# Joint output scales for a pair of statistics, mix ahead of the down product, mixing matrices loaded three quads ahead

### What is the reference?

```python
def cond(x, conditions, weights):          # x (128, 32, 256), weights (200, 32, 32)
    return jnp.einsum('bct,bcd->bdt', x, weights[conditions])

def act_quant(x):
    scale = 127.0 / jnp.clip(jnp.max(jnp.abs(x), axis=-1, keepdims=True), 1e-5)
    return jnp.clip(jnp.round(x * scale), -128.0, 127.0) / scale

def weight_quant(w):
    scale = 1.0 / jnp.clip(jnp.mean(jnp.abs(w)), 1e-5)
    return jnp.clip(jnp.round(w * scale), -1.0, 1.0) / scale

def bitlinear(x, w):
    return jnp.einsum('bsd,hd->bsh', act_quant(x), weight_quant(w))

# w1 (1024, 256), w2 (256, 1024)
out = x + bitlinear(gelu(bitlinear(cond(x, conditions, weights), w1)), w2)
```

### What does the change do?

The scales are held in four groups of four columns: two for a pair of y and two for the two tiles of g whose scales are made in the same stretch. One `tensor_tensor` (`out_scales`) makes the output scales of a pair and of two tiles; before, each tile had an `o_scale` and each pair an `h_scale` operation. In the loop VectorE takes a pair's maximum, step and inverse ahead of the result and the maximum of the tile; the step is two operations of one column. TensorE's order in a step is up, (mix), down, turn. ScalarE rounds a pair at the end of an even step, behind the copy of the turned tile, and no longer in an odd step ahead of it. Eight tiles' matrices are gathered directly (six before), the last two behind the gather of whole samples; the scratch tensor is stored in one DMA. The loads of a quad's matrices and of its x are issued three quads ahead, and results are stored by the quad except at the end. The diff, cut to its core:

```diff
@@ -55,9 +55,10 @@
     QUADS = TILES // QUAD
     DK, HK = D // P, H // P
     HALF = 512
-    DIRECT = 6
+    DIRECT = 8
     RING = 4
     TURNED = 3
+    GROUPS = 4
     WARM_UP = 4, 9, 2, 2
 
     x_rows = x.rearrange("b c t -> (b c) t").rearrange("(n p) t -> p n t", p=P)
@@ -103,28 +104,23 @@
         w2_part = sb("w2_part", [P, 2], F32)
...
-            def load_mix(quad, parity):
-
-                for j in range(SPT):
-                    rows = mix_dram.rearrange("(n j) c d -> j c n d", j=SPT)[j][:, bass.ds(QUAD * quad, QUAD), :]
-                    diag = mix[parity][C * j:C * j + C, :].rearrange("c (k p) -> c k p", k=QUAD)
-                    sp.dma_start(diag[:, :, C * j:C * j + C], rows).then_inc(mix_in[parity], 16)
-
-            def store_mix(first, end):
-                sp.wait_ge(samples_in, 16)
-                return sp.dma_start(mix_dram.rearrange("b c d -> b (c d)")[first:end, :], mix_samples[first:end, :])
-
-            def load_mix_pair3():
-
-                for j in range(SPT):
-                    rows = mix_dram.rearrange("(n j) c d -> j c n d", j=SPT)[j][:, DIRECT:2 * QUAD, :]
-                    diag = mix[1][C * j:C * j + C, :].rearrange("c (k p) -> c k p", k=QUAD)
-                    sp.dma_start(diag[:, DIRECT - QUAD:QUAD, C * j:C * j + C], rows).then_inc(mix_in[1], 16)
+            def load_mix(quad, samples):
+
+                sp.wait_ge(y_ready, 2 * quad - 2)
+                for j in samples:
+                    rows = mix_dram.rearrange("(n j) c d -> j c n d", j=SPT)[j][:, QUAD * quad:QUAD * (quad + 1), :]
+                    diag = mix[quad % 2][C * j:C * j + C, :].rearrange("c (k p) -> c k p", k=QUAD)
+                    sp.dma_start(diag[:, :, C * j:C * j + C], rows).then_inc(mix_in[quad % 2], 16)
...
-            store_mix(SPT * DIRECT, 2 * QUAD * SPT).then_inc(first_stored, 16)
-            store_mix(2 * QUAD * SPT, B).then_inc(mix_stored, 16)
-            sp.wait_ge(zeros_ready, 3)
-            sp.wait_ge(first_stored, 16)
-            load_mix_pair3()
+            sp.wait_ge(samples_in, 16)
+            sp.dma_start(mix_dram.rearrange("b c d -> b (c d)")[SPT * DIRECT:B, :],
+                         mix_samples[SPT * DIRECT:B, :]).then_inc(mix_stored, 16)
             sp.wait_ge(x_in, 32)
             load_x(2 * QUAD, QUAD).then_inc(x_in, 16)
             sp.wait_ge(mix_stored, 16)
-            sp.wait_ge(y_ready, 2)
-            load_mix(2, 0)
+            load_mix(2, range(SPT))
             sp.wait_ge(x_in, 48)
             load_x(3 * QUAD, QUAD).then_inc(x_in, 16)
-            sp.wait_ge(y_ready, 4)
+            load_mix(3, range(SPT))
             turn_pair(3, 1)
-            load_mix(3, 1)
-            with sp.Fori(1, QUADS // 2 - 1) as i:
-                for parity in range(2):
-                    quad = 2 * i + parity
-                    turn_pair(2 * quad, 0)
-                    store(2 * quad - 4)
-                    sp.wait_ge(x_in, 16 * quad + 32)
-                    load_x(QUAD * (quad + 2), QUAD).then_inc(x_in, 16)
-                    turn_pair(2 * quad + 1, 1)
-                    store(2 * quad - 3)
-                    sp.wait_ge(y_ready, 2 * quad + 2)
-                    load_mix(quad + 2, parity)
-            for quad in range(QUADS - 2, QUADS):
-                for n in range(2):
-                    turn_pair(2 * quad + n, n)
-                    store(2 * quad - 4 + n)
-            for pair in range(TILES // 2 - 4, TILES // 2 - 1):
-                store(pair)
-            for tile in (TILES - 2, TILES - 1):
-                sp.wait_ge(o_free, tile + 1 + len(o_of))
-                sp.dma_start(out_rows[:, tile:tile + 1, :], x_tiles[:, tile:tile + 1, :]).then_inc(stored, 16)
-            sp.wait_ge(stored, 16 * (TILES // 2 + 1))
+
+            for quad in range(1, QUADS - 1):
+                turn_pair(2 * quad + 2, 0)
+                if quad >= 2:
+                    store(QUAD * (quad - 2), QUAD)
+                if quad + 3 < QUADS:
+                    load_mix(quad + 3, range(SPT // 2))
+                if quad + 3 < QUADS:
+                    load_mix(quad + 3, range(SPT // 2, SPT))
+                turn_pair(2 * quad + 3, 1)
+                if quad + 3 < QUADS:
+                    sp.wait_ge(x_in, 16 * quad + 48)
+                    load_x(QUAD * (quad + 3), QUAD).then_inc(x_in, 16)
+            store(QUAD * (QUADS - 3), QUAD)
+            for first, count in ((TILES - 8, 2), (TILES - 6, 2), (TILES - 4, 2), (TILES - 2, 1), (TILES - 1, 1)):
+                store(first, count)
+            sp.wait_ge(stored, 16 * (QUADS - 2 + 5))
...
+            gather(range(0, DIRECT - 2))
 
             pool.wait_ge(cond_col_ready, 1)
             nc.gpsimd.indirect_dma_start(
                 out=mix_samples[:, :], out_offset=None, in_=cond_w.rearrange("s c d -> s (c d)"),
                 in_offset=bass.IndirectOffsetOnAxis(ap=cond_col[:, :], axis=0)).then_inc(samples_in, 16)
+            gather(range(DIRECT - 2, DIRECT))
...
-            def step(i, k, stage1_n=None, parity=0):
-                s = QUAD * i + k
-                up(s, k, 2 * i + k // 2)
-                down(s - 4, k)
+            def step(quad, k, stage1_n=None, parity=0):
+                s = QUAD * quad + k
+                up(s, k, quad)
                 if stage1_n is not None:
-                    mix_pair(i + 1, parity, stage1_n)
+                    mix_pair(quad + 1, stage1_n, parity)
+                down(s - 4, k, quad - 1)
                 turn(s - 2, (k - 2) % RING)
...
-            def pair_max(pair, n):
+            def pair_max(pair, p4):
                 dve.wait_ge(y_ready, pair + 1)
-                nc.vector.tensor_reduce(y_max[:, 2 * n:2 * n + 2], y_ps[:, :].rearrange("p (e t) -> p e t", e=2),
+                nc.vector.tensor_reduce(y_at(p4, top), y_ps[:, :].rearrange("p (e t) -> p e t", e=2),
                                         AX.X, ALU.max, apply_absolute_value=True).then_inc(y_max_done, 1)
 
-            def pair_step(pair, n):
+            def pair_step(pair, p4):
                 dve.wait_ge(y_max_done, pair + 1)
-                nc.vector.tensor_scalar(y_step[:, 2 * n:2 * n + 2], y_max[:, 2 * n:2 * n + 2], EPS, INV_QMAX,
-                                        ALU.max, ALU.mult).then_inc(y_step_done, 1)
-
-            def pair_inv(pair, n):
+                for e in range(2):
+                    ins = nc.vector.tensor_scalar(y_at(p4, unit, e, 1), y_at(p4, top, e, 1), EPS, INV_QMAX,
+                                                  ALU.max, ALU.mult)
+                ins.then_inc(y_step_done, 1)
+
+            def pair_inv(pair, p4):
                 dve.wait_ge(y_step_done, pair + 1)
-                nc.vector.reciprocal(y_inv[:, 2 * n:2 * n + 2], y_step[:, 2 * n:2 * n + 2]).then_inc(y_inv_ready, 1)
-
-            def pair_h_scale(n):
-                nc.vector.tensor_scalar(h_scale[:, 2 * n:2 * n + 2], y_max[:, 2 * n:2 * n + 2], EPS, w1_unit[:, :],
-                                        ALU.max, ALU.mult).then_inc(h_scale_ready, 1)
-
-            def copy_pair(pair, n):
-
-                if isinstance(pair, int) and pair < TURNED:
-                    dve.wait_ge(yt_ps_ready, pair + 1)
-                    nc.vector.tensor_scalar(y_t[:, n, :], yt_ps[:, 0:2 * D], -HALF_OFFSET, None,
-                                            ALU.add).then_inc(y_t_ready, 1)
-                else:
-                    dve.wait_ge(y_turned_in, 16 * (pair + 1 - TURNED))
-                    nc.vector.tensor_copy(y_t[:, n, :], y_turned[:, n, :]).then_inc(y_t_ready, 1)
-
-            def tile_max(s, k):
+                nc.vector.reciprocal(y_at(p4, inverse), y_at(p4, unit)).then_inc(y_inv_ready, 1)
+
+            def pair_scales(pair, p4):
+                pair_max(pair, p4)
+                pair_step(pair, p4)
+                pair_inv(pair, p4)
+
+            def copy_pair(pair):
+
+                dve.wait_ge(yt_ps_ready, pair + 1)
+                nc.vector.tensor_scalar(y_t[:, pair % 2, :], yt_ps[:, 0:2 * D], -HALF_OFFSET, None,
+                                        ALU.add).then_inc(y_t_ready[pair % 2], 16)
+
+            def tile_max(s, t8):
                 dve.wait_ge(g_ready, s + 1)
-                nc.vector.tensor_reduce(g_max[:, k:k + 1], g[:, k, :], AX.X, ALU.max,
+                nc.vector.tensor_reduce(g_at(t8, top), g[:, t8 % RING, :], AX.X, ALU.max,
                                         apply_absolute_value=True).then_inc(g_max_done, 1)
 
-            def o_scale_of(s, k):
-                place = RING if isinstance(s, int) and s == TILES - 1 else k
-                return o_scale[:, place:place + 1]
-
-            def tile_step(s, k):
+            def tile_step(s, t8):
                 dve.wait_ge(g_max_done, s + 1)
-                nc.vector.tensor_scalar(g_step[:, k:k + 1], g_max[:, k:k + 1], EPS, INV_QMAX,
+                nc.vector.tensor_scalar(g_at(t8, unit), g_at(t8, top), EPS, INV_QMAX,
```

(187 more changed lines are left out.)

121 lines of the change are left out of this document (60 added, 61 removed).

### Where does the old version spend its time?

How to read it: one execution, slowest core, us unless ns; L and a number is a source line. 1 busy time by engine, 2 the same in 40 slices (tenths; PEclk the granted TensorE clock), 3 DMA queues, 4 the chain that set the end, 5 groups by cost and what they waited for, 6 DMA issues and landing times.

```text
span 106.9 us, 2653 instructions
## 1 busy us (share of the span) xinstructions
PE 95.3 (89%) x773; PEld 67.7 (63%) x773; DVE 92.6 (87%) x270; ACT 83.4 (78%) x112; POOL 46.1 (43%) x56
## 2 busy tenths in 40 slices
PE   4975685969799999999999999999999999798990
PEld 1433363646567777777777777776777776566770
DVE  5267879899699998998999999989999999599981
ACT  4026979398898988989797979797979797996710
POOL 6577706542525352625262525352535344435400
PEclk9999999999999999999999999999999999999999
DMA  0997465555713854275328343843314140403025
GB/s 11 305 300 242 161 232 172 156 140 112 227 24 76 269 61 118 52 192 174 101 51 272 88 104 77 234 128 76 94 53 108 39 122 25 135 12 107 0 98 196
DMA packets 21731, 13.75 MB, mean 129 GB/s; under 512 B 11668, under 2 KB 20980, under 8 KB 21724
## 3 DMA queue, kind: packets, MB, share of 16 engines
q1 hardware_dynamic: 21244, 13.05, 43.3%
q0 software_dynamic: 336, 0.62, 1.8%
q10 hardware_dynamic: 144, 0.00, 0.1%
HBM read 7.34 MB, written 4.62 MB: 112 GB/s over the span
## 4 chain that ended last, share of the span: by engine, by line
PE 49%; DMA 12%; DVE 9%; issue 8%; ACT 7%; POOL 7%; SPq 3%; POOLq 1%; ACTq 0%; DVEq 0%
PE h_ps L417 15%; PE gt_ps L442 8%; PE y_ps L406 8%; PE yt_ps L458 7%; PE o_ps L458 7%; POOL mix_rows L334 6%; DMA mix_samples<-in_cond_w,cond_col 5%; DMA mix<-mix_dram 3%; ACT g L798 3%; ACT g_t L807 3%; PE h_ps L458 3%; DVE g_max L593 2%; DMA y_turned<-y_int 2%; DMA mix_dram<-mix_samples 2%; PE h_ps L476 2%
## 5 line engine op out<-in xcount | busy, mean ns | idle before, releaser
L356 POOL TENSOR_SCALAR g_mag<-g,g_inv 128x1024 f32<-128x1024 f32 x31 | 34.7, 1119 | 46.5 <-DVE g_inv L611 46.5
L593 DVE TENSOR_REDUCE g_max<-g 128x1 f32<-128x1024 f32 x32 | 38.8, 1212 | 0.8 <-ACT g L798 0.7
L798 ACT ACTIVATE g<-h_ps,h_scale 128x1024 f32<-128x1024 f32 x32 | 36.0, 1125 | 0.6 <-PE h_ps L417 0.6
L417 PE MATMUL h_ps<-w_t,y_t 128*128 128x512 bf16 x128 | 32.9, 379 | 0.6 <-ACT w_t L826 0.6
L807 ACT ACTIVATE g_t<-gt_ps 128x1024 bf16<-128x1024 f16 x29 | 29.8, 1028 | 2.7 <-PE gt_ps L442 2.4
L406 PE MATMUL y_ps<-x_all,mix 128*128 (+1 forms) x64 | 17.0, 387 | 3.0 <-ACT mix L821 1.1
L442 PE MATMUL gt_ps<-ident,g_mag 128*128 128x128 f16 x240 | 18.3, 219 | 1.2 <-ACT g_t L807 0.6
L442 PEld LDWEIGHTS gt_ps<-ident,g_mag 128*128 128x128 f16 x240 | 15.7, 98 | 4.1 <-POOL g_mag L356 1.8
L417 PEld LDWEIGHTS h_ps<-w_t,y_t 128*128 128x128 bf16 x128 | 11.2, 98 | 8.5 <-ACT w_t L826 0.8
L782 ACT ACTIVATE y_int<-y_ps,y_inv 128x256 int16<-128x256 f32 x26 | 10.9, 470 | 6.0 <-DVE y_inv L575 6.0
L458 PE MATMUL yt_ps<-w_t,g_t 128*128 128x256 bf16 x112 | 14.5, 273 | 0.0
(11 more groups left out here) (79 smaller groups left out, 72.2 us busy)
## 6 DMA issues: line engine op xcount, KB each, us to landing
out<-x_all SPq DMA_DIRECT2D x15, 256.0 KB, 2.2
x_all<-in_x SPq DMA_DIRECT2D x7, 512.0 KB, 3.6
w_in<-in_w SPq DMA_DIRECT2D x2, 512.0 KB, 4.4
w_in<-in_w SPq DMA_DIRECT2D x4, 256.0 KB, 3.3
x_all<-in_x SPq DMA_DIRECT2D x2, 256.0 KB, 4.9
mix_dram<-mix_samples SPq DMA_DIRECT2D x1, 384.0 KB, 2.9
mix<-mix_dram SPq DMA_DIRECT2D x24, 16.0 KB, 1.7
out<-x_all SPq DMA_DIRECT2D x2, 128.0 KB, 1.9
```

Source lines behind the costliest of these rows:

```text
L356: nc.gpsimd.tensor_scalar(g_mag[:, k, :], g[:, k, :], g_inv[:, k:k + 1], MAGIC, ALU.mult, ALU.add).then_inc(g_mag_ready, 1)
L417: ins = nc.tensor.matmul(h_ps[k % 2][:, n * HALF:(n + 1) * HALF], y_t[:, k // 2, (k % 2) * D + c * P:(k % 2) * D + (c + 1) * P], w1_t[:, c ...
L593: nc.vector.tensor_reduce(g_max[:, k:k + 1], g[:, k, :], AX.X, ALU.max, apply_absolute_value=True).then_inc(g_max_done, 1)
L798: nc.scalar.activation(g[:, k, :], h_ps[k % 2][:, :], ACT.Gelu_apprx_tanh, scale=h_scale[:, k:k + 1]).then_inc(g_ready, 1)
```

### What were the times without the change?

| | |
|---|---|
| median of 3 runs | 108.71 us (108.58 to 108.84) |
| profiled execution, its own time | 108.67 us |
| its span | 106.9 us, granted TensorE clock 1.00 throughout |
| TensorE matmul busy | 95.3 us (89%) |
| VectorE busy | 92.6 us (87%) |
| ScalarE busy | 83.4 us (78%) |
| GpSimd busy | 46.1 us (43%) |
| `o_scale` on VectorE (128x1), x32 | 204 ns each |
| `g_step` on VectorE (128x1), x32 | 150 ns each |
| load of matrices from the scratch tensor, x24 | 16 KB each, 1.7 us from issue to landing |

### What was expected?

The prediction took TensorE to bound the middle of the run, and summed 0.1 (middle) + 0.3 (start) + 0.9 (end) = 1.3 us won: 108.71 - 1.3 = 107.4 us, range 106.4 to 108.7.

### Faster or slower?

Slower: a run takes 1.4% more time than it did.

| | before | after |
|---|---|---|
| median, measured together | 108.78 us (4 runs) | 110.54 us (4 runs, 110.22 to 110.69) |
| ratio | | 1.0145, 95% interval 1.0091 to 1.0199 |
| profiled execution | 108.67 us, span 106.9 | 110.52 us, span 108.4 |

The change makes the kernel slower by 1.45%, 1.8 us, where 107.4 us was forecast. The granted clock does not explain it: it was between 0.996 and 0.999 in all four runs after, and 1.00 in the profiled execution before. In some executions of most kernels here it falls to its lower level for a few microseconds, which lengthens them by about 1 us; where that touches a comparison, the medians of the executions with a clock of at least 0.99 are given and called undisturbed.

A forecast was written before the change was run, and what follows sets the result against it.

The forecast's parts named there:

- TensorE bounds the middle, so what VectorE does there hardly matters: Mid-loop: TensorE busy 8.00 of 8.00 us, VectorE 7.62; joint scales' saving on VectorE buys almost nothing, 0.1 us allowed.
- The way to be slower: Loop: late even-tile maximum delays GpSimd's rounding, TensorE waits 0.2 us per pair, 2.4 us, giving 109.9 us; slower 0.11.
- The start: Start of loop: two matrix waits, 1.84 us, go; rounding and the mix ahead of down return most; 0.3 us won.
- The end: End of run: the cast's 1.23 us wait goes, and most of TensorE's waits of 0.65 and 0.57 us; 0.9 us won.

The follow-up runs named there:

- the re-dealt stream: Changed kernel with VectorE's even steps reordered: pair's maximum, step, tile's result, pair's inverse, tile's maximum, cast, tile's step and inverse; undisturbed median 109.55 us, ratio to before 1.0089.

### Why was the prediction wrong?

**The main cause.** The kernel went from 108.78 to 110.54 us because its loop of 12 pairs became 2.13 us longer (60.53 to 62.66 us), and three quarters of that come from the new order of the work, not from the joint scales. With the orders of TensorE, VectorE and ScalarE as before and everything else changed, the loop took 61.06 us, 1.60 us less. Of the 0.53 us that stay, some 0.2 us are steady pairs of 5.29 instead of 5.25 us, which come with the joint scales and one-column steps, and the rest is scatter as far as is known (the kernel before with SyncE's loop written out took 60.83 us in the loop). With the joint scales and one-column steps alone the whole kernel took 1.0001 of its former time (0.9961 to 1.004). Inside the new order the largest part that a run isolates is VectorE's stream. Taken pair first, each inverse waits for the step directly ahead of it, and a pair takes 5.42 us instead of 5.25. With the result of a tile put between the pair's step and its inverse, and the inverse ahead of the tile's maximum, nothing else touched, the loop took 61.51 us and the kernel 109.55 us, 1.0 us less.

**The step that failed: TensorE bounds the middle, so what VectorE does there hardly matters.** The prediction read TensorE at 8.00 of 8.00 us and VectorE at 7.62, took the smaller number for room, and counted only what the change takes off VectorE, 0.1 us won; the loop lost 2.13 us. VectorE had hardly any room. Its operations overlap a little and its dependent ones leave short gaps, so busy time says little; what tells is that from 30 to 84 us it waited for something outside itself once, for 0.3 us. The change took one operation to a pair off VectorE, and its round still grew by 0.17 us, since neighbours of two independent chains start 0.08 to 0.12 us apart and an inverse 0.18 to 0.19 us behind its own step. After it VectorE waited for no other engine, while TensorE was busy 64.00 us from 30 to 96 us instead of 65.35. Twelve times 0.17 is 2.0 us, near the 2.13 us measured, but that agreement is in part luck: over ten pairs the mean round grew by 0.13 us (5.33 to 5.46), and the re-dealt stream gave back only 1.15 us of the loop.

The Trainium skill says in "VectorE: DVE Perf Modes", section "The DRAIN you can't avoid", that a read on VectorE of what its preceding operation wrote is not safe without a semaphore or an operation between. The kernel's waits between maximum, step and inverse are semaphores of that kind; an operation put between step and inverse is what the faster order has.

**The way to be slower was named with nearly the right size, by luck, and with the wrong mechanism.** The prediction gave 109.9 us for the case that the tile's maximum, behind the pair's scales, makes the rounding late and costs 0.2 us in each pair at the turn. The loop did lose 0.18 us to a pair, but in the changed kernel TensorE waited at the up product, for the cast (0.8 us in the three waits that the profile names, 30 to 96 us), and not at the turn. Starting the cast 1.6 us earlier gave nothing: the loop period stayed at 5.48 us and the wait moved to the turn. Which operation TensorE is seen to wait for was a symptom of a stream that was too long.

**The start: forecast 0.3 us won, measured 0.33 us lost.** Both waits for matrices went, and the mix started when the rounding was done, 26.93 us against a forecast of 26.70 at the earliest. But the down product, which before had run during that wait, now followed the mix, so the new order gave back all that the rest of the change had won and not only most of it. With the mix alone put back behind the down product the stretch from the first pair's maximum to the turn of tile 2 took 17.00 us, against 17.81 before and 17.85 after. The rest of the 0.33 us lies ahead of that, where the first pair's maximum came 0.29 us later; in six more profiles with the same start and no fall of the clock there it came anywhere between 10.65 and 11.23 us, so this part is within the scatter.

**The end: forecast 0.9 us won, measured 1.50 us won.** The mechanism held. The last pair's cast had waited 1.23 us for its transfer, and TensorE 0.65 us for ScalarE's copy and 0.57 us for GpSimd's rounding; after the change none of these waits is there. The term was under-sized; the waits of TensorE account for 1.22 us of it, and the last 0.28 us were not isolated. With ScalarE's order put back the cast waited 1.35 us again, and the kernel still took 110.41 us, since the loop became 0.5 us shorter.

**Two terms were missing.** From the last result to the end of the span it took 2.66 us instead of 2.19, and the time outside the span rose from 1.73 to 2.15 us. With the orders as before and the stores by the pair again the first was back at 2.17 us. Writing out SyncE's loop in the kernel before changed neither (2.16 and 1.76 us). The second was 2.07 us with the gathering of eight tiles, the single store of the scratch tensor and the earlier loads, and 1.80 us without them; which of them it is was not tried.

**What stays open.** The re-dealt stream left the loop 1.0 us above the kernel before. About half of that is there with the old orders too (61.06 us). For the other half the trace points at ScalarE: only about every second pair became shorter, and in one of the others the second tile's maximum started 0.17 us later behind the result than in the changed kernel; the waits that the profile names ahead of that maximum are for the GELU (0.9 us in four waits, 30 to 96 us). No run tried that. Putting the mix alone back behind the down product took the kernel to 116.28 us, since VectorE, pair first, then waited for the mix 12 times, 6.7 us in all: so the parts of the order can't be priced one by one.

### What carries over to other kernels?

Where two engines run in step, a busy share below 1 may hide an engine without any room, and the length of its round can't tell, since all engines take the same time for a round: count how long it waits for something outside itself. If that is next to nothing, as with VectorE here (0.3 us in 54 us), what a new order adds to it lengthens the loop, though another engine is the busiest. On VectorE the order of small operations is a cost of its own: let two independent chains alternate, and put an independent larger operation behind a step whose result the next one needs. Fewer operations in a row of dependent ones can be slower than more of them in two rows.

### What did the runs show of the hardware?

- VectorE's cast from int16 to bf16 (128x512) took 0.28 us alone. Put directly behind the pair's maximum in the changed kernel, it started 0.40 us into GpSimd's 1.12 us of rounding and took 0.87 us; it ended 0.15 us after that. Where it met only the last 0.27 us of the rounding, it took 0.42 us. VectorE's maxima and results that ran beside the same rounding kept their 0.68, 1.21 and 0.48 us. The Trainium skill says in "GPSIMD Engine Reference", section "Specifications", that GpSimd's SBUF interfaces are shared with VectorE and that there is contention with VectorE's instructions in a two-port mode or with two SBUF inputs; the trace of the moved cast agrees for the cast, though it doesn't show the mode.
- The granted clock fell from 2.4 to 1.2 GHz in some executions and not in others of the same kernel. In the changed kernel with the cast alone moved, ahead of the result, it did so in three of four. In its profile TensorE had waited 1.87 us for the rounding, and the stretch behind it had a granted clock of 0.55:

```profile
27.00:30.00 3.00, 3.00 (x13) 2.05 (x13) 1.68 (x8) 1.58 (x2) 1.12 (x1) 0.55 0.30 56
```

  The changed kernel has the same wait of 1.87 us and kept its clock in all four runs, so the wait alone does not decide it.
- Stores of 512 KB instead of 256 KB earlier in the kernel lengthened the time between the last result and the end of the span by 0.5 us, although the last five stores have the same size in both.
